# An attention and expert layer on 8 cores: keys, own tokens, output weights and second expert weights laid out in HBM so that the rows of one partition stand together

## The chip, the cores and the metric

One Trainium2 chip, all 8 of its cores. Each core runs the same program on its own share of the tokens; nothing passes between the cores. The metric is the device time in microseconds of the slowest core.

## The reference

Two blocks in a row, on x of shape (2, 1024, 128), float32:

```python
x = x + layernorm(attention(layernorm(x), Wq, Wkv, null_kv, Wout))
x = x + layernorm(experts(layernorm(x), gate_w, w1, w2, w3, sw1, sw2, sw3))
```

The attention has 16 heads of 64 that share one set of keys, which are the values as well (`kv = x @ Wkv`, with one null key ahead of it), with a causal mask. The experts are 8 gated ones with a hidden width of 352, of which each token takes the best two, and a shared one with a hidden width of 192: `silu(x @ a) * (x @ c) @ b`.

## The kernel before

A core holds 256 queries (its own tokens, every fourth of one batch row) and all 1024 keys of that row. The order of `x_keys` is made on the host: each tile of 128 rows begins with the core's own 32 tokens. Every product is made in parts of a high and a low piece, so that each float32 operand is rounded first (ScalarE) and the rest taken next (VectorE or GpSimd).

**The loads** are all issued by SyncE in one list written out by hand (lines 433 to 456): the keys in three transfers, of tiles 0 and 1, of 2 and 3, and of 4 to 7 (L434), then `wide_f` (L436: the identity, Wkv, the gate weights and a few constants), the first quarter of Wq (L437), `wide_b` (L438: bf16 masks), the rest of Wq (L439), the first chunk of the up weights (L456), the own tokens `x_own` (L442), `wout` (L443), `select` (L444), three more chunks of up weights, the shared down weights `sw2` (L448) and the experts' down weights `w2` (L449). After that SyncE waits for buffers to come free. In this kernel the keys, own tokens, `wout` and `w2` stand in HBM so that each partition of the destination takes several separate rows of 128 floats (512 B): 2, 2 and 4 rows for the three key transfers, 2 for `x_own`, 8 for `wout`, 22 for `w2`.

**The opening stage**, with which the change has to do:

- TensorE has nothing to compute yet and runs 24 products of constants (`keep_warm`, L950, called at L955).
- VectorE clears some buffers, then takes the statistics of the keys (`statistics`, L1267) in three parts, one for each transfer: part 0, part 1, `aggregate(0, HK)` for tiles 0 to 3, part 2, and then the scales and the normalized tiles `xn` (L1288). Part 2 stands ahead of the scales of the first half in VectorE's order, so what it waits for delays them as well.
- ScalarE takes the square root of the first half's variances (L552), waits for `wide_f`, rounds Wkv (L614), normalizes tile 2 (L609), takes the second half's square root, waits for the first quarter of Wq (L618), rounds it (L619), and normalizes tile 6.
- TensorE waits for `wide_f`, then transposes the tiles 0 to 7 in order (L960), two of which (2 and 6) come from ScalarE; then it projects the keys (`keys_of`, L965), for which it has also waited for `wide_b`.

After that come the queries and, for each quad of heads, row maxima (L794), scores (L837, L841), exponentials on ScalarE (L662, L669) and the weighted sums (L893); GpSimd adds up the probabilities and rounds expert weights. Then the output projection, the two norms, the expert stage (L1098, L545) and the store. `wout` is first read by VectorE at L1314, together with the own tokens at L1316, and `w2` by ScalarE at L594.

The lines of the loads that are touched:

```python
for loaded, (t0, t1) in zip(keys_loaded, KEYS_AT_A_TIME):
    sp.dma_start(xk_sb[:, t0:t1, :], x_keys[t0 * P:t1 * P, :].rearrange("(t p) d -> p t d", p=P)
                 ).then_inc(loaded, 16)
```

Of the kernel before, what the change touches and what calls it, by code (L numbers as in the profile page):

```python
# [15 lines left out]
P = 128  # L16
# [6 lines left out]
def pieces_of_hidden(experts, hid, shared_hid):  # L23

    shared = [(c, min(P, shared_hid - c), None) for c in range(0, shared_hid, P)]
    pieces = shared[:1]  # L30
    owners = []
    for c in range(0, experts * hid, P):
        owner = (c // hid, (c + P - 1) // hid)

        if owner[0] != owner[1] or owner not in owners:
            owners.append(owner)
        pieces.append((shared_hid + c, P, len(owners) - 1))
    return pieces + shared[1:]
# [23 lines left out]
def sandwich_layer(nc, x_own, x_keys, wq, wide_f, wide_b, wout, w_up, sw2, w2, select, out):  # L62
# [3 lines left out]

    TOK, D = x_own.shape
    N = x_keys.shape[0]  # L70
    DH = 64
    HEADS = wq.shape[1] // DH
    QH = 4
# [1 line left out]
    PAIRS = HEADS // 2  # L75
    KB = N // P
    STRIDE = N // TOK
    TB = TOK // P
    GQ = P // QH
    E = select.shape[0] - DH  # L80
    UNITS_UP = w_up.shape[2]
    SHID = sw2.shape[0]
    HID = w2.shape[0] // E
    K_SCALE = float(DH) ** -0.5
    assert D == P and DH == 64 and N == 2 * CH and TB == 2 and GQ * KB == TOK and KB == 8

    PIECES = pieces_of_hidden(E, HID, SHID)
    NPC = len(PIECES)
    SHARED = [i for i, (_, _, gate) in enumerate(PIECES) if gate is None]
    gated = {i: n for n, i in enumerate(i for i in range(NPC) if i not in SHARED)}  # L90
    GATES = select.shape[1]
# [26 lines left out]
    def total(parts):  # L118
        return sum(QH * (t1 - t0) for _, t0, t1 in parts)
# [32 lines left out]
    for g in range(KB):  # L152
        seen = P * (g + 1) + 2
        n = -(-seen // CH)
# [55 lines left out]
    with ExitStack() as ctx:  # L210
        def sb(name, shape, dt=F32):
            return ctx.enter_context(nc.sbuf_tensor(name, shape, dt))

        def sem(name):
            return ctx.enter_context(nc.semaphore(name))

        x_sb, xk_sb = sb("x_sb", [P, TB, D]), sb("xk_sb", [P, KB, D])
        xn = sb("xn", [P, KB, D])
        xo_hi, xo_lo = sb("xo_hi", [P, TOK], F32R), sb("xo_lo", [P, TOK], F32R)

        early = sb("early", [P, 2, N + HEADS * DH], F32R)
        (xk_hi, wq_hi), (xk_lo, wq_lo) = [(early[:, i, 0:N], early[:, i, N:]) for i in range(2)]
        stats, mv = sb("stats", [P, KB, 6]), sb("mv", [P, KB, 2])
# [10 lines left out]
        wkv_hi, wkv_lo = sb("wkv_hi", [P, 2 * DH], F32R), sb("wkv_lo", [P, 2 * DH], F32R)  # L234
        kf = sb("kf", [DH, N + 2])
        keys_both = sb("keys_both", [P, 2, N + 2], F32R)
# [14 lines left out]
        wout_sb = sb("wout_sb", [P, PAIRS, D])  # L251
# [17 lines left out]
        down_w = sb("down_w", [P, NPC, D])  # L269
# [4 lines left out]
        keys_pieces = keys_both[:].rearrange("p i n -> p (i n)")[:, 0:2 * N].rearrange("p (i d) -> p i d", d=D)  # L274
        BEHIND = min(NPC - 1, early_pieces.shape[1] - NPC)
        assert BEHIND + keys_pieces.shape[1] >= NPC and all(rows == P for _, rows, _ in PIECES[:-1])

        def down_low_part(i0, i1):
# [15 lines left out]
        own_loaded, keys_loaded = sem("own_loaded"), [sem(f"keys_loaded{n}") for n in range(len(KEYS_AT_A_TIME))]  # L294
        wide_loaded, masks_loaded = sem("wide_loaded"), sem("masks_loaded")
        wq_loaded, wq_rest_loaded = sem("wq_loaded"), sem("wq_rest_loaded")
        sel_loaded, sel_ready, wout_loaded = sem("sel_loaded"), sem("sel_ready"), sem("wout_loaded")
# [80 lines left out]
        def chunk(c):  # L378
            return slice(c * CW, (c + 1) * CW)
# [42 lines left out]
        @block.sync  # L422
        def _(sp):
            def move_queries(q):

                sp.wait_ge(q_high, 2 * (q + 1))
                if q >= 2:

                    sp.wait_ge(scores_ready, start[q - 1])
                sp.dma_start(q_hi[0:DH, q % 2, :].bitcast(F32), q_split[0:DH, q % QB, :].bitcast(F32)  # L430
                             ).then_inc(q_moved[q - 1], 16)

            for loaded, (t0, t1) in zip(keys_loaded, KEYS_AT_A_TIME):
                sp.dma_start(xk_sb[:, t0:t1, :], x_keys[t0 * P:t1 * P, :].rearrange("(t p) d -> p t d", p=P)  # L434
                             ).then_inc(loaded, 16)
            sp.dma_start(wide_sb[:], wide_f).then_inc(wide_loaded, 16)  # L436
            sp.dma_start(wq_raw[:, 0:QW], wq[:, 0:QW]).then_inc(wq_loaded, 16)  # L437
            sp.dma_start(wideb_sb[:], wide_b).then_inc(masks_loaded, 16)  # L438
            sp.dma_start(wq_raw[:, QW:], wq[:, QW:]).then_inc(wq_rest_loaded, 16)  # L439
            for c in range(NCHUNK):  # L440
                if c == 1:
                    sp.dma_start(x_sb[:], x_own.rearrange("(t p) d -> p t d", p=P)).then_inc(own_loaded, 16)  # L442
                    sp.dma_start(wout_sb[:], wout.rearrange("(p k) n -> k p n", k=P)).then_inc(wout_loaded, 16)  # L443
                    sp.dma_start(sel_raw, select.rearrange("e g n -> e (g n)")).then_inc(sel_loaded, 16)  # L444
                if c == NRAW:
                    for i in SHARED:
                        c0, rows, _ = PIECES[i]
                        sp.dma_start(down_w[0:rows, i, :], sw2[c0:c0 + rows, :]).then_inc(down_loaded, 16)  # L448
                    sp.dma_start(down_w[:, min(gated):max(gated) + 1, :], w2.rearrange("(i p) d -> p i d", p=P)  # L449
                                 ).then_inc(down_loaded, 16)  # L450
                if c == NRAW + 2:
                    move_queries(1)
                if c >= NRAW:

                    sp.wait_ge(up_low, c - NRAW + 1)
                sp.dma_start(wu_raw[:, c % NRAW, :, :], w_up[:, :, chunk(c)]).then_inc(up_loaded[c], 16)  # L456
            for q in range(2, QUADS):
                move_queries(q)
            for t in range(TB):
                sp.wait_ge(result_ready, t + 1)  # L460
                sp.dma_start(out[t * P:(t + 1) * P, :], result[:, t, :]).then_inc(stored, 16)
            sp.wait_ge(stored, 16 * TB)
# [1039 lines left out]
```

## Time and profile before

| What | us |
|---|---|
| median of 3 runs | 129.35 (129.09 to 129.54) |
| the profiled execution, its own time | 130.24 |
| its span on the slowest core (core 2) | 128.4 |
| spans of the other seven cores | 124.8 to 128.0 |
| TensorE busy on core 2 | 116.6 (91%) |
| VectorE / ScalarE / GpSimd busy on core 2 | 90.9 / 77.4 / 79.9 |
| HBM read by a core | 7.15 MB |
| DMA packets of a core | 6703, of which 5596 are of 512 B to 2 KB |

The span runs from a core's first to its last instruction; the execution's own time has 1.8 us more, which lie around it. All times of the rows are counted from the start of the span of the core that is named. A DMA's time to landing is counted from its issue by SyncE. The DMA share is the mean busy share of a core's 16 DMA engines; a share over 1 means that packets of one engine overlap. The granted clock (PEclk) is the part of TensorE's full clock of 2.4 GHz that it was given: 1.00 is 2.4 GHz, 0.50 is 1.2 GHz.

### The profile page before, as it was taken

The numbers are of one execution on the slowest core, as the hardware profiler recorded it, in microseconds if no ns is written. First come the engines' busy times: TensorE is split into PE (matmuls) and PEld (weight loads), VectorE is DVE, ScalarE is ACT, GpSimd is POOL, SyncE is SP. The second block draws the span as 40 slices with busy tenths as digits, with TensorE's granted clock in tenths as the row PEclk, the third lists the DMA queues.
The fourth block names the chain that finished last, engine by engine and source line by source line (L and its number), as shares of the span: only waits on it lengthen the run. The fifth ranks groups of instructions, "written<-read, shape, count | busy, mean of one in ns | idle before, by whom it ended". The sixth has DMA issues, their size and how long they took to land.

```text
span 128.4 us, 2343 instructions; the slowest of 8 cores (124.8 to 128.4 us)
## 1 busy us (share of the span) xinstructions
PE 116.6 (91%) x788; PEld 83.7 (65%) x788; DVE 90.9 (71%) x251; ACT 77.4 (60%) x166; POOL 79.9 (62%) x82
## 2 busy tenths in 40 slices
PE   6966999999887999999999999999989999999970
PEld 2324846677563676546654566779479999988950
DVE  5539278877878476875656995766548588999923
ACT  4017497756366848215866335065759799965581
POOL 6003574098998489991889809239190599957800
PEclk9999599999999999999999999999999999999999
DMA  3889999827204160030000000000000000000001
GB/s 75 145 251 276 202 229 316 239 37 226 82 0 120 20 190 0 0 84 0 0 5 0 0 0 0 8 0 0 0 5 0 0 0 0 5 3 0 0 0 41
DMA packets 6703, 8.21 MB, mean 64 GB/s; under 512 B 412, under 2 KB 5596, under 8 KB 6692
## 3 DMA queue, kind: packets, MB, share of 16 engines
q1 hardware_dynamic: 6692, 8.07, 25.0%
q8 instruction: 6, 0.10, 0.3%
q14 instruction: 5, 0.04, 0.1%
HBM read 7.15 MB, written 0.13 MB: 57 GB/s over the span
## 4 chain that ended last, share of the span: by engine, by line
PE 58%; POOL 11%; DVE 10%; issue 7%; DMA 5%; ACT 4%; POOLq 1%; SPq 1%; DVEq 0%
POOL probs L545 11%; PE o_ps L893 11%; PE misc L794 8%; PE scores L841 7%; PE scores L837 6%; DMA xk_sb<-x_keys 5%; PE scores L1098 4%; PE misc L893 3%; PE misc L808 2%; DVE misc L1188 2%; PE misc L779 2%; DVE q_hi L1213 2%; PE misc L941 2%; PE scores L865 2%; PE scores L950 1%
## 5 line engine op out<-in xcount | busy, mean ns | idle before, releaser
L419 POOL TENSOR_TENSOR psums<-psums,probs 128x512 f32<-128x512 f32 (+6 forms) x27 | 29.9, 1106 | 11.1 <-ACT probs L669 5.0
L669 ACT ACTIVATE probs<-scores 128x512 f32<-128x512 f32 (+3 forms) x20 | 15.2, 767 | 13.2 <-PE scores L865 7.3
L545 POOL TENSOR_TENSOR probs<-probs,comb_wide 128x256 f32<-128x256 f32 x22 | 18.5, 872 | 6.6 <-ACT comb_wide L740 4.5
L1188 DVE CUSTOM_DVE_ANT_0 misc<-misc,wideb_sb 128x258 f32<-128x258 f32 (+2 forms) x32 | 14.6, 470 | 9.5 <-PE misc L794 9.4
L480 POOL TENSOR_TENSOR wu_lo<-wu_raw,wu_hi 128x752 fp32r<-128x752 f32 x8 | 14.3, 1787 | 3.4 <-ACT wu_hi L584 3.4
L837 PE MATMUL scores<-q_split,keys_both 128*128 128x512 f32 (+3 forms) x48 | 15.9, 363 | 0.0
L841 PE MATMUL scores<-q_hi,keys_both 128*128 128x512 f32 (+3 forms) x48 | 15.1, 354 | 0.7 <-DVE q_hi L1213 0.6
L1404 DVE TENSOR_TENSOR q_split<-probs,q_hi 128x256 fp32r<-128x256 f32 (+1 forms) x24 | 14.9, 642 | 1.2 <-ACT q_hi L728 1.2
L1192 DVE TENSOR_REDUCE m_part<-misc 128x1 f32<-128x384 f32 (+2 forms) x24 | 12.9, 552 | 0.8 <-PE misc L794 0.7
L794 PE MATMUL misc<-keys_both,q_split 128*128 128x258 f32 (+5 forms) x42 | 11.6, 361 | 0.6 <-DVE m_part L1188 0.6
L893 PE MATMUL o_ps<-probs,v_sb 128*64 128x256 f32 (+6 forms) x108 | 12.0, 352 | 0.0
L728 ACT ACTIVATE q_hi<-probs 128x256 fp32r<-128x256 f32 (+1 forms) x24 | 9.6, 417 | 3.0 <-POOL probs L545 3.0
L662 ACT ACTIVATE psums<-scores 128x512 f32<-128x512 f32 (+1 forms) x6 | 4.4, 740 | 11.1 <-PE scores L865 7.2
L841 PEld LDWEIGHTS scores<-q_hi,keys_both 128*128 128x128 f32 x48 | 8.9, 188 | 3.0 <-issue 1.6
L1098 PE MATMUL scores<-xo_hi,wu_hi 128*128 128x256 f32 (+1 forms) x46 | 9.6, 290 | 0.8 <-DVE probs L1398 0.4
L1398 DVE TENSOR_TENSOR probs<-xk_sb,scores 128x256 f32<-128x256 f32 (+1 forms) x23 | 9.2, 410 | 1.4 <-ACT xk_sb L717 1.4
L837 PEld LDWEIGHTS scores<-q_split,keys_both 128*128 128x128 f32 x48 | 8.6, 188 | 1.9 <-issue 0.8
L893 PEld LDWEIGHTS o_ps<-probs,v_sb 128*64 128x64 f32 x108 | 6.5, 136 | 4.7 <-issue 2.9
L794 PEld LDWEIGHTS misc<-keys_both,q_split 128*128 128x128 f32 x42 | 6.6, 189 | 4.3 <-issue 2.4
L950 PE MATMUL misc<-key_scale 128*128 128x512 bf16 x27 | 8.5, 482 | 1.0 <-POOL eps_sb L469 1.0
L717 ACT ACTIVATE xk_sb<-scores 128x256 f32<-128x256 f32 (+1 forms) x23 | 8.6, 381 | 1.1 <-DVE probs L1398 0.8
L1098 PE MATMUL scores<-xo_hi,wu_lo 128*128 128x256 f32 (+1 forms) x46 | 9.1, 279 | 0.0
(195 smaller groups left out, 263.6 us busy)
## 6 DMA issues: line engine op xcount, KB each, us to landing
wu_raw<-w_up SPq DMA_DIRECT2D x8, 376.0 KB, 6.2
q_hi<-q_split SPq DMA_DIRECT2D x3, 256.0 KB, 4.8
wout_sb<-wout SPq DMA_DIRECT2D x1, 512.0 KB, 9.9
heads_out<-select SPq DMA_DIRECT2D x1, 504.0 KB
psums<-wq SPq DMA_DIRECT2D x1, 384.0 KB, 7.1
xk_sb<-x_keys SPq DMA_DIRECT2D x2, 128.0 KB, 3.0
xk_sb<-x_keys SPq DMA_DIRECT2D x1, 256.0 KB, 6.8
wideb_sb<-wide_b SPq DMA_DIRECT2D x1, 168.5 KB, 6.5
```

The costliest lines, as they stand in the source:

```text
L419: eng.tensor_tensor(acc, acc, probs[:, step_no[s] % NPB, off:off + w], ALU.add).then_inc(summed, 1)
L480: pool.tensor_tensor(wu_lo[:, :, chunk(c)], wu_raw[:, c % NRAW, :, :], wu_hi[:, :, chunk(c)].bitcast(F32), ALU.subtract).then_inc(up_low, 1)
L545: pool.tensor_tensor(hidden[0:rows, i % NH, :], hidden[0:rows, i % NH, :], comb_wide[0:rows, gate, :], ALU.mult).then_inc(scaled, 1)
L669: done = act.activation(probs[:, step_no[s] % NPB, 0:total(parts) - first], step_cols(s)[:, first:total(parts)], ACT.Exp)
L794: mm = pe.matmul(bank[:, 0:n], queries_now[:, g * P:(g + 1) * P], k_hi[:, c0:c0 + n], start=True, stop=True)
L837: pe.matmul(dst, k_hi[:, kb * P:(kb + 1) * P], q_split[:, q % QB, cols], start=first, stop=False, skip_group_check=True)
L841: return pe.matmul(dst, k_lo[:, kb * P:(kb + 1) * P], q_hi[:, par, cols], start=False, stop=True, skip_group_check=True)
L893: mm = pe.matmul(bank[odd * DH:(odd + 1) * DH, dst], v_sb[:, kb, :], parity_of(src, odd), start=kb == 0 and (t0 == 0 or q == QUADS - 1), s ...
L1098: mm = pe.matmul(up_bank(i)[0:rows, m, :], weights[:, m, c0:c0 + rows], tokens[:], start=m == 0 and weights is wu_hi and tokens is xo_hi, ...
L1188: dve.tensor_tensor_reduce(out=bank, in0=bank, in1=maskn[:, 3 * P + 2 - n:], scale=1.0, scalar=LOWEST, op0=ALU.add, op1=ALU.max, accum_out ...
L1192: dve.tensor_reduce(part, bank, AX_X, ALU.max).then_inc(unit_max, 1)
L1404: dve.tensor_tensor(hidden_lo[0:rows, i % NHS, :], hidden[0:rows, i % NH, :], hidden_hi[0:rows, i % NHS, :].bitcast(F32), ALU.subtract).th ...
```

## The change

The host writes four of the inputs in another order, `rows_together`: all that one partition takes from a tensor stands in one row. The loads read this layout, and the program's sizes, which came from the old shapes, come from the new ones. The values that land, their places in SBUF, the order of issue, the number of transfers and their semaphores are the same. `sw2`, Wq, `select` and the up weights keep their layout.

```diff
-    TOK, D = x_own.shape
-    N = x_keys.shape[0]
+    TOK, D = out.shape
+    N = x_keys.shape[1] // D * P
...
-    HID = w2.shape[0] // E
+    HID = w2.shape[1] // D * P // E
...
-                sp.dma_start(xk_sb[:, t0:t1, :], x_keys[t0 * P:t1 * P, :].rearrange("(t p) d -> p t d", p=P)
+                sp.dma_start(xk_sb[:, t0:t1, :], x_keys[:, t0 * D:t1 * D].rearrange("p (t d) -> p t d", d=D)
...
-                    sp.dma_start(x_sb[:], x_own.rearrange("(t p) d -> p t d", p=P)).then_inc(own_loaded, 16)
-                    sp.dma_start(wout_sb[:], wout.rearrange("(p k) n -> k p n", k=P)).then_inc(wout_loaded, 16)
+                    sp.dma_start(x_sb[:], x_own.rearrange("p (t d) -> p t d", d=D)).then_inc(own_loaded, 16)
+                    sp.dma_start(wout_sb[:], wout.rearrange("k (p n) -> k p n", n=D)).then_inc(wout_loaded, 16)
...
-                    sp.dma_start(down_w[:, min(gated):max(gated) + 1, :], w2.rearrange("(i p) d -> p i d", p=P)
+                    sp.dma_start(down_w[:, min(gated):max(gated) + 1, :], w2.rearrange("p (i d) -> p i d", d=D)
...
+    def rows_together(a):
+
+        return np.ascontiguousarray(a.reshape(-1, P, a.shape[1]).transpose(1, 0, 2).reshape(P, -1))
...
-        "wide_f": None, "wide_b": None, "wout": np.asarray(L0_attn_Wout),
+        "wide_f": None, "wide_b": None, "wout": rows_together(np.asarray(L0_attn_Wout)),
...
-            "x_own": np.ascontiguousarray(x[b, c::per]), "x_keys": x[b, order], **same,
+            "x_own": rows_together(x[b, c::per]), "x_keys": rows_together(x[b, order]), **same,
```

`w2` goes through `rows_together` in the same way.

## Rows read from the trace of the kernel before

**Rows 1.** Page, the chain that ended last, share of the span by line.

```profile
POOL probs L545 11%; PE o_ps L893 11%; PE misc L794 8%; PE scores L841 7%; PE scores L837 6%; DMA xk_sb<-x_keys 5%; PE scores L1098 4%; PE misc L893 3%; PE misc L808 2%; DVE misc L1188 2%; PE misc L779 2%; DVE q_hi L1213 2%; PE misc L941 2%; PE scores L865 2%; PE scores L950 1%
```

**Rows 2.** Spans of the cores and mean granted TensorE clock.

```profile
core 2: 128.4 us, clock 0.987
...
core 4: 124.8 us, clock 0.998
core 5: 127.0 us, clock 0.987
core 6: 128.0 us, clock 0.976
core 7: 124.9 us, clock 0.992
```

**Rows 3.** Chain of core 2 in order of time: start us, us, what.

```profile
1.74 6.82 DMA xk_sb<-x_keys
...
8.58 0.87 DVE stats L1267 x4
...
12.47 0.76 PE scores L965
```

**Rows 4.** Timeline, VectorE's third statistics on cores 4, 5 and 7: start us, us.

```profile
5.80 0.87 DVE L1267 BATCH_NORM_STATS2 stats<-xk_sb 128x6 f32<-128x128 f32 x4
...
7.18 0.87 DVE L1267 BATCH_NORM_STATS2 stats<-xk_sb 128x6 f32<-128x128 f32 x4 [1.61 <-DMA xk_sb<-x_keys]
...
6.26 0.87 DVE L1267 BATCH_NORM_STATS2 stats<-xk_sb 128x6 f32<-128x128 f32 x4
```

**Rows 5.** Page, DMA issues of core 2: count, KB each, us to landing.

```profile
xk_sb<-x_keys SPq DMA_DIRECT2D x1, 256.0 KB, 6.8
...
wide_sb<-wide_f SPq DMA_DIRECT2D x1, 136.5 KB, 6.8
...
down_w<-w SPq DMA_DIRECT2D x1, 0.5 KB, 13.0
```

**Rows 6.** DMA of core 4 between 11.0 and 11.5 us: packets, queue.

```profile
DMA packets 309, 0.17 MB, mean 331 GB/s; under 512 B 5, under 2 KB 309, under 8 KB 309
...
q1 hardware_dynamic: 309, 0.17, 107.7%
```

**Rows 7.** Stretches of core 2, then core 4: engines busy, PEclk, DMA share, GB/s.

```profile
2.00:3.00 1.00, 1.00 (x4) 0.30 (x2) 0.80 (x1) 0.22 (x2) 0.75 (x1) 1.00 1.08 211
8.00:9.00 1.00, 0.62 (x3) 0.10 (x1) 0.42 (x3) 0.00 (x0) 0.00 (x0) 1.00 1.02 365
9.00:10.00 1.00, 0.00 (x0) 0.00 (x0) 0.96 (x10) 0.69 (x3) 0.00 (x0) 1.00 0.93 292
13.00:14.00 1.00, 1.00 (x4) 0.73 (x3) 0.74 (x2) 0.84 (x2) 0.08 (x1) 0.50 1.08 220
...
2.00:3.00 1.00, 1.00 (x4) 0.30 (x2) 0.80 (x1) 0.23 (x2) 0.75 (x1) 1.00 0.75 212
```

**Rows 8.** Timeline, TensorE on core 7, its opening stage.

```profile
0.97 8.20 PE L950 MATMUL misc<-key_scale 128*128 128x512 bf16 x24 [0.97 <-POOL eps_sb L469]
...
9.02 1.20 PE L960 MATMUL scores<-wide_sb,xn 128*128 128x128 f32 x8
...
10.39 0.47 PE L965 MATMUL scores<-early,wkv_hi 128*128 128x512 f32 x1 [0.18 <-ACT early L570]
```

**Rows 9.** Timeline, TensorE's first key projection on cores 4 and 5.

```profile
10.19 0.47 PE L965 MATMUL scores<-early,wkv_hi 128*128 128x512 f32 x1
...
11.07 0.62 PE L965 MATMUL scores<-early,wkv_hi 128*128 128x512 f32 x1
```

**Rows 10.** Timeline, ScalarE on core 2 (first) and core 4: waits for weights.

```profile
9.04 0.31 ACT L614 ACTIVATE wkv_hi<-wide_sb 128x128 fp32r<-128x128 f32 x1 [2.94 <-DMA wide_sb<-wide_f]
...
8.76 0.42 ACT L619 ACTIVATE early<-psums 128x256 fp32r<-128x256 f32 x1 [1.10 <-DMA psums<-wq]
```

**Rows 11.** First readers on core 2: w2 in the timeline, then wout by its line.

```profile
61.77 1.05 ACT L594 ACTIVATE early<-down_w 128x1024 fp32r<-128x1024 f32 x1
...
L1314 DVE TENSOR_REDUCE w_sum<-wout_sb x1: 1220/1220/1220, 40.9 to 40.9; 128x8 f32<-128x1024 f32 x1
```

More of the change, by code:

```diff
@@ L1449 @@
             select[half + owner, g, np.arange(P)] = 1
+    def rows_together(a):
+        return np.ascontiguousarray(a.reshape(-1, P, a.shape[1]).transpose(1, 0, 2).reshape(P, -1))
     same = {
         "wq": np.asarray(L0_attn_Wq),
-        "wide_f": None, "wide_b": None, "wout": np.asarray(L0_attn_Wout),
+        "wide_f": None, "wide_b": None, "wout": rows_together(np.asarray(L0_attn_Wout)),
         "w_up": np.ascontiguousarray(np.stack([side_by_side(L0_ffn_sw1, L0_ffn_w1),
                                                side_by_side(L0_ffn_sw3, L0_ffn_w3)], axis=1)),
-        "sw2": np.asarray(L0_ffn_sw2), "w2": np.asarray(L0_ffn_w2).reshape(E * HID, D), "select": select,
+        "sw2": np.asarray(L0_ffn_sw2), "w2": rows_together(np.asarray(L0_ffn_w2).reshape(E * HID, D)), "select": select,
     }
```

## The prediction, written before the change was run

> **What bounds the kernel now.** I read the chain of the slowest core first, by line [rows 1]. Most of it is TensorE, GpSimd and VectorE work that the change leaves alone. One link is a transfer: the keys, 5% of the span. No other load has a share there, so of the four re-laid tensors only the keys can matter directly.
>
> Next the spans of the cores [rows 2]. Cores 4 and 7 end at 124.8 and 124.9 us, core 2 at 128.4, all with the same program: 3.5 us lie between them, and the metric is the slowest. The chain in order of time shows where that comes from [rows 3]. Core 2's third key transfer is issued at 1.74, takes 6.82 us, and VectorE's third statistics start at 8.58; the first key projection starts 3.89 us later, at 12.47. On cores 4, 7 and 5 the same statistics start at 5.80, 6.26 and 7.18 [rows 4] and the projection at 10.19, 10.39 and 11.07 [rows 8, 9]. From that projection to the end of the span it takes 124.8 - 10.19 = 114.6 us on core 4 and 124.9 - 10.39 = 114.5 on core 7, but 115.9 on both core 2 (128.4 - 12.47) and core 5 (127.0 - 11.07). So a late core loses twice: by the late start, and by 1.35 us after it. The second loss is the clock. On core 2 the granted clock is 0.50 (1.2 GHz) in 13 to 14 us, after a TensorE that was idle from 8.6 to past 10 (0.00 busy in 9 to 10) [rows 7]. Core 5's projection has the long form as well, 0.62 us against 0.47.
>
> **The keys.** They are 4 x 128 x 2 x 512 B = 524 KB in 1024 pieces of 512 B. After: 128 + 128 + 128 = 384 pieces, of 1024, 1024 and 2048 B. What a piece costs: in a stretch where nearly all packets are short, 309 packets kept 16 engines busy at 107.7% for 0.5 us [rows 6], 1.077 x 16 x 500 / 309 = 28 ns, so 1024 of them are 28.7 us, 1.8 us on each of 16 engines. Longer packets move 365 GB/s at a share of 1.02 against 331 at 1.08 [rows 6, 7]; at that rate the same bytes take 1.8 x (331 / 1.077) / (365 / 1.02) = 1.5 us. The gain from the rate alone is thus **0.3 us**, and this is the lower bound of the part.
>
> But 1.8 us of packets do not explain a landing 6.8 us after the issue [rows 5]. In 2 to 3 us cores 2 and 4 moved the same bytes (211 and 212 GB/s), at a share of 1.08 on core 2 and 0.75 on core 4 [rows 7]: packets stood still in the engines, and a transfer lands with its last engine. An engine held up has 64 pieces of keys to get through before, 24 after. How much of the hold-up goes with the pieces no row shows. Upper bound: the third statistics can't start before the first two parts and the aggregation are through, which on core 4 is 5.80, so core 2 can gain 8.58 - 5.80 = 2.8 us. I take 2.1 to 2.4, between the bounds and near the upper one, because cores 4 and 7 get there already with full descriptor counts and only need not be held up; core 2's statistics then start at 6.3, as core 7's do.
>
> **What is late next.** By its statistics alone the projection on core 2 would start at 6.3 + 3.89 = 10.2. Three other waits stand beside it. The 24 warm-up products: on core 7 they run to 9.17 by the model, the transposes follow at 9.02 with no idle time, and the projection at 10.39 [rows 8]. `wide_f` and the first quarter of Wq, which SyncE issues behind the keys on the same queue: core 2's ScalarE got `wide_f` at 9.04 and waited 2.94 us for it, core 4's got Wq at 8.76 after 1.10 us [rows 10] and projected 1.43 us later, at 10.19. `wide_f` landed 6.8 us after its issue, as the keys did [rows 5], so I expect it to move with them; if it stayed at 9.04, ScalarE's chain behind it (as from 8.76 on core 4, with one rounding and one tile more, near 1.2 us) would give 9.04 + 1.2 + 1.43 = 11.7, a gain of 0.8. I take 10.5: core 7's value with 0.1 for whichever of the three is last. The start then gains 12.47 - 10.5 = **2.0 us**.
>
> **The clock.** If TensorE goes from its warm-up into the transposes without the idle stretch of 9 to 10 us, the 1.35 us need not be lost. Core 6 also has a low mean clock (0.976) [rows 2], and eight cores have eight chances to be caught somewhere. I count half: **0.7 us**; ends 0 and 1.35.
>
> **The other three tensors.** `x_own` has 128 pieces for 256, `wout` 128 for 1024, `w2` 128 for 2816. `wout` is first read at 40.9 and `w2` at 61.77 [rows 11], while `w2` landed 13.0 us after an issue near 14.4 [rows 5]; the own tokens are read behind `wout`. Cost and gain: nothing. Their cover is over 20 us of attention; were it gone, `w2` would be worth some us. They are issued after everything the opening waits for, so they can't speed it. On SyncE the chunks of up weights and the move of the queries are queued behind them and can only go out earlier; what SyncE then waits for is GpSimd's rounding, which is untouched.
>
> **Sum** against the profiled execution: 130.24 - 2.0 - 0.7 = 127.5. The median, 129.35, lies 0.9 below that execution, as its slowest core will have been less late than core 2 here. The end value does not hang on that: it is built from where the cores stop being held by keys, 1.8 + 114.6 + 10.5 = 126.9 with no low clock and 128.2 with it. I forecast **127.5** in the median too, and for this case 126.6 to 128.5.
>
> **Rivals.**
> 1. *The pieces were not what held the keys* (22%). The same bytes come through the same engines, and a first packet that stands still does so whatever its length; only the 0.3 us is won, on a core that is slowest by chance. For it: the share of 1.08 at 211 GB/s on core 2 with the same pieces as core 4. Against: a held-up engine still has its remaining pieces to run. This includes that source and destination rows are not joined into long pieces at all; then packets stay at 6703. Time 129.35 - 0.3 = 129.05, or 129.35.
> The Trainium skill, page "DMA: Bandwidth & Descriptors", section "Specifications", puts the smallest transfer for line rate at 512 B. By that rule pieces of 512 B are already good enough, the 0.3 us shrinks to nothing, and the change would give this rival's time.
> 2. *Slower: the start of the keys gets worse* (13%). Before, the first transfer reads a whole block of 128 KB; after, each of the three takes a stripe out of all 524 KB. If packets stand still at a first touch of a region, as those in core 2's stretch of 2 to 3 us did, the first transfer now meets all of them and the third comes behind it. It decides if the third transfer lands later than 8.56 on the slowest core; one more hold-up of the size between cores 4 and 5 (7.18 - 5.80 = 1.4) costs 129.35 + 1.4 = 130.8.
> 3. *The clock takes it back* (10%). The cores start earlier, but one of eight is still caught at 1.2 GHz, or more than once, with the start improved by the 0.8 us of an unmoved `wide_f`: 129.35 - 0.8 = 128.6.
>
> **The numbers.** Forecast 55%, at 127.5. The range takes in rival 3 and most of rival 1: 126.6 to 129.5; outside are rival 2 and the far edges. A measurement of this kernel can tell 0.3% (0.39 us) from no change. Faster: the forecast, rival 3 and 3 in 100 of rival 1, 0.68. Within: 17 in 100 of rival 1. Slower: rival 2 and the last 2 in 100 of rival 1, 0.15.
>
> **What would show it.** Right: the packets fall from 6703 by at least 640 for the keys, 128 for `x_own` and 896 for `wout`; the third statistics start before 6.5 on every core; the warm-up products end and the transposes begin without a gap; the projection is at 10.2 to 10.7 on all cores; no granted clock of 0.50 before 15 us; from the projection to the end still 114.5 us. Wrong: keys landing as spread as before (5.8 to 8.6) would mean rival 1, a first landing later than 3.8 rival 2. If the keys come early but ScalarE still waits until 9 us for `wide_f`, the gain stops at 0.8 us. If the end moves and the opening doesn't, the reasoning is wrong altogether.

## The result and the profile after

The change makes the kernel 1.2% faster: ratio 0.988, interval 0.986 to 0.991, medians of 20 runs 128.50 against 129.62 us. The profiled execution took 128.35 us for 130.24, and its slowest span is 126.6 for 128.4. Ratios and their intervals go by executions in the chip's faster state, while the mean spans below leave out only the five executions of over 135 us, in which one die ran slower throughout.

The page of the kernel after, its slowest core (core 2): packets, the chain by line, DMA issues.

```profile
DMA packets 4463, 8.21 MB, mean 65 GB/s; under 512 B 412, under 2 KB 3676, under 8 KB 4324
...
POOL probs L545 11%; PE o_ps L893 11%; PE misc L794 8%; PE scores L841 8%; PE scores L837 7%; PE scores L1098 4%; DMA xk_sb<-x_keys 3%; PE misc L893 3%; PE misc L808 2%; DVE misc L1188 2%; PE misc L779 2%; DVE q_hi L1213 2%; PE misc L941 2%; PE scores L865 2%; PE scores L950 1%
...
xk_sb<-x_keys SPq DMA_DIRECT2D x1, 256.0 KB, 4.4
```

Against 6703 packets, and a third key transfer of 6.8 us [rows 5]. The keys' share of the chain is 3% for 5% [rows 1].

The spans and mean clocks of all cores after:

```profile
core 0: 124.6 us, clock 0.999
core 1: 124.9 us, clock 0.991
core 2: 126.6 us, clock 0.986
core 3: 125.5 us, clock 0.977
core 4: 124.8 us, clock 0.999
core 5: 126.4 us, clock 0.976
core 6: 124.9 us, clock 0.990
core 7: 126.4 us, clock 0.986
```

To be set beside rows 2. There are still two kinds of cores, near 124.8 and near 126.4, with core 3 at 125.5 between them. The timelines of core 2 and then core 3 show that it is no longer the keys that part them:

```profile
0.98 8.28 PE L950 MATMUL misc<-key_scale 128*128 128x512 bf16 x24 [0.98 <-POOL eps_sb L469]
...
6.04 0.87 DVE L1267 BATCH_NORM_STATS2 stats<-xk_sb 128x6 f32<-128x128 f32 x4
...
9.09 1.04 PE L960 MATMUL scores<-wide_sb,xn 128*128 128x128 f32 x8
10.47 0.47 PE L965 MATMUL scores<-early,wkv_hi 128*128 128x512 f32 x1 [0.34 <-POOL early L476]
...
5.34 0.84 DVE L1267 BATCH_NORM_STATS2 stats<-xk_sb 128x6 f32<-128x128 f32 x4
...
9.20 0.47 PE L965 MATMUL scores<-early,wkv_hi 128*128 128x512 f32 x1
```

On core 2 the third statistics are at 6.04 for 8.58 [rows 3], and the warm-up products run straight into the transposes, with no idle stretch. Core 3 projects its keys first of all cores, at 9.20, and still ends at 125.5: 116.3 us later, where cores 0, 1, 4 and 6 take 114.6 or 114.7. The difference is a low clock in another place. Stretches of core 3, then of core 2 (columns as in rows 7):

```profile
16.00:17.00 1.00, 0.70 (x3) 0.25 (x3) 0.94 (x4) 0.96 (x5) 0.55 (x1) 1.00 0.98 183
17.00:18.00 1.00, 1.00 (x4) 0.87 (x5) 0.97 (x4) 0.18 (x2) 0.20 (x1) 0.68 1.15 259
18.00:19.00 1.00, 1.00 (x5) 0.87 (x4) 0.64 (x3) 0.00 (x0) 0.00 (x0) 0.50 1.08 342
...
35.00:36.00 1.00, 0.30 (x2) 0.10 (x2) 0.59 (x3) 1.00 (x3) 0.91 (x2) 1.00 0.58 78
36.00:37.00 1.00, 0.79 (x4) 0.37 (x3) 0.87 (x2) 1.00 (x1) 0.84 (x1) 1.00 0.78 265
37.00:38.00 1.00, 0.96 (x3) 0.37 (x3) 0.97 (x2) 0.04 (x1) 0.84 (x4) 0.83 0.12 42
38.00:39.00 1.00, 1.00 (x9) 0.71 (x9) 0.97 (x2) 0.70 (x1) 1.00 (x2) 0.50 0.00 0
```

TensorE falls to 1.2 GHz within 17 to 18 us on core 3 (and on core 5), and within 37 to 38 us on core 2 (and core 7). Ahead of it lies a microsecond in which it was busy 0.70 (core 3, directly before) or 0.30 (core 2, with one of 0.79 between). Such a microsecond does not always bring a fall: cores 0, 1, 4 and 6 are busy 0.69 or 0.70 in 17 to 18 us as well, as core 5 is, and keep the full clock. Core 4:

```profile
17.00:18.00 1.00, 0.69 (x3) 0.25 (x3) 0.94 (x4) 0.96 (x5) 0.01 (x1) 1.00 1.08 365
```

What it waited for ahead of the second place, core 2's TensorE timeline:

```profile
33.85 0.87 PE L893 MATMUL o_ps<-probs,v_sb 128*64 128x256 f32 x8
35.70 0.39 PE L802 MATMUL misc<-wide_sb,m_all 128*8 128x128 f32 x2 [0.98 <-DVE m_all L1199]
```

### The profile page after: what moved, and what is told of

It reads as the page before. It is cut to its first block, busy times and chain, and to the rows that moved or that the text cites. A ratio compares the mean times of both kernels' runs of the same rounds, so it can differ in the third digit from the quotient of the medians.

```text
span 126.6 us, 2342 instructions; the slowest of 8 cores (124.6 to 126.6 us)
## 1 busy us (share of the span) xinstructions
PE 116.7 (92%) x788; PEld 83.6 (66%) x788; DVE 91.0 (72%) x251; ACT 77.6 (61%) x166; POOL 79.8 (63%) x82
## 4 chain that ended last, share of the span: by engine, by line
PE 59%; POOL 12%; DVE 12%; issue 7%; ACT 4%; DMA 3%; POOLq 1%; SPq 0%; DVEq 0%
POOL probs L545 11%; PE o_ps L893 11%; PE misc L794 8%; PE scores L841 8%; PE scores L837 7%; PE scores L1098 4%; DMA xk_sb<-x_keys 3%; PE misc L893 3%; PE misc L808 2%; DVE misc L1188 2%; PE misc L779 2%; DVE q_hi L1213 2%; PE misc L941 2%; PE scores L865 2%; PE scores L950 1%
## 5 line engine op out<-in xcount | busy, mean ns | idle before, releaser
L841 PE MATMUL scores<-q_hi,keys_both 128*128 128x512 f32 (+3 forms) x48 | 15.6, 363 | 0.7 <-DVE q_hi L1213 0.6
L893 PE MATMUL o_ps<-probs,v_sb 128*64 128x256 f32 (+6 forms) x108 | 12.5, 362 | 0.0
L950 PE MATMUL misc<-key_scale 128*128 128x512 bf16 x27 | 9.1, 510 | 1.0 <-POOL eps_sb L469 1.0
```

Source lines behind the costliest of these rows:

```text
L841: return pe.matmul(dst, k_lo[:, kb * P:(kb + 1) * P], q_hi[:, par, cols], start=False, stop=True, skip_group_check=True)
L893: mm = pe.matmul(bank[odd * DH:(odd + 1) * DH, dst], v_sb[:, kb, :], parity_of(src, odd), start=kb == 0 and (t0 == 0 or q == QUADS - 1), s ...
```

## The experiments

Each ran in five rounds against the kernel before. The slowest of eight cores is a coarse measure, as one unlucky core sets it. So the table also has the mean over all cores and executions of a core's span, as a difference to the kernel before in the same rounds (interval from the scatter of the executions), and the share of cores whose mean clock is below 0.9885, which in the profiled executions are those with a stretch at 1.2 GHz before the last microseconds. Landing: the third key transfer in the profiled execution, mean and latest of the eight cores. Old order: a transfer reads one stretch, and a partition's rows lie far apart in it. Stripes: all keys of a partition stand in one row, as in the change, and a transfer reads a part of each row. Blocks: each transfer has a stretch of its own, with a partition's rows together in it. Long: pieces of 1024 and 2048 B.

| kernel | keys in HBM | pieces | landing, us | mean span, us | low clock | ratio |
|---|---|---|---|---|---|---|
| before | old order | 1024 x 512 B | 5.2, 6.8 | 0 | 0.51 | 1 |
| after | stripes | 384, long | 4.2, 4.6 | | 0.28 | 0.988 |
| a1_keys_only | stripes | 384, long | 4.2, 5.0 | -1.30 ± 0.27 | 0.23 | 0.986 ± 0.007 |
| a2_without_keys | old order | 1024 x 512 B | 5.2, 6.2 | -0.17 ± 0.25 | 0.53 | 1.002 ± 0.003 |
| b1_block_joined | blocks | 384, long | 4.2, 4.8 | -1.18 ± 0.24 | 0.27 | 0.989 ± 0.005 |
| a3_keys_gap | stripes | 1024 x 512 B | 4.4, 5.1 | -0.99 ± 0.38 | 0.42 | 0.987 ± 0.006 |
| c2_keys_gap_again | stripes | 1024 x 512 B | 4.5, 5.3 | -0.73 ± 0.21 | 0.35 | 0.992 ± 0.003 |
| b2_pieces_256 | stripes | 2048 x 256 B | 4.7, 5.7 | -0.52 ± 0.23 | 0.38 | 0.993 ± 0.003 |
| c3_old_order_spread | old order, spread | 1024 x 512 B | 4.7, 5.1 | -0.44 ± 0.22 | 0.35 | 0.995 ± 0.003 |
| b3_block_gap | blocks | 1024 x 512 B | 4.7, 5.1 | +0.18 ± 0.25 | 0.55 | 0.997 ± 0.002 |
| c1_before_fill | old order | 1024 x 512 B | 5.2, 6.3 | -0.31 ± 0.17 | 0.24 | 0.998 ± 0.003 |
| a4_fill | stripes | 384, long | 4.3, 5.9 | -1.76 ± 0.22 | 0.00 | 0.980 ± 0.004 |
| b4_fill_warm20 | stripes | 384, long | 4.1, 5.5 | -1.55 ± 0.26 | 0.06 | 0.982 ± 0.005 |
| c4_block_joined_fill | blocks | 384, long | 4.2, 4.8 | -1.45 ± 0.15 | 0.00 | 0.982 ± 0.003 |

In all of these kernels but a1 and c1 the other three tensors are laid out as in the change. The kernel after was timed apart from these; its mean core span was 125.2, against 126.2 to 126.5 of the kernel before in the three series here. The landings are of one execution each: the layout of after has its latest at 4.6, 5.0 (a1), 5.9 (a4) and 5.5 us (b4), so a late core has become rarer, not impossible. The medians in us of the 59 executions of before and of after, a4 and c4 are 129.7, 128.4, 127.1 and 127.2.

**Which tensor: a1_keys_only, a2_without_keys.** The change made for the keys alone, or for the other three alone.

```diff
-sp.dma_start(x_sb[:], x_own.rearrange("p (t d) -> p t d", d=D))
+sp.dma_start(x_sb[:], x_own.rearrange("(t p) d -> p t d", p=P))        # a1; wout and w2 in the same way
-sp.dma_start(xk_sb[:, t0:t1, :], x_keys[:, t0 * D:t1 * D].rearrange("p (t d) -> p t d", d=D))
+sp.dma_start(xk_sb[:, t0:t1, :], x_keys[t0 * P:t1 * P, :].rearrange("(t p) d -> p t d", p=P))   # a2
```

> Only the keys are laid out anew; own tokens, output weights and second expert weights as before. Theory (only the keys wait at the start): the third key transfer lands 3.5 to 4.6 us after its issue on every core, the first key projection stands at 9.2 to 10.5 us, and the ratio to the kernel before is 0.988, within 0.003, as with the whole change. Rival (the shorter queue behind the keys, with fewer pieces of output weights and own tokens, is what frees the engines for the weights of the start): landing of wide_f and Wq stays spread over 4.0 to 6.8 us, and the ratio is 0.994 or above.

> The keys as before; own tokens, output weights and second expert weights laid out anew. Theory: the third key transfer lands anywhere from 4.0 to 6.8 us after its issue, and the ratio to the kernel before is 1.000 within 0.003. Rival: 0.994 or below.

The keys carry all of it (-1.30 us of mean span), the others nothing that can be told (-0.17 ± 0.25). a1's ratio of 0.986 is within what I had written; its landings, 3.1 to 5.0 us, spread a little further than that. With the keys alone `wide_f` and Wq land early as well, at 3.9 to 5.4 and 4.1 to 6.1 us after their issue: the shorter queue behind the keys is not what brings them.

**Piece or place: a3_keys_gap.** All laid out as in the change, but each row of the keys has 512 unread bytes behind it, so rows can't be joined.

```diff
-x_keys[:, t0 * D:t1 * D].rearrange("p (t d) -> p t d", d=D)
+x_keys.rearrange("p (t e) -> p t e", e=2 * D)[:, t0:t1, 0:D]
```

> The whole change, but each row of the keys is followed in HBM by 512 B that are not read, so that the keys go in 1024 pieces of 512 B again, in the new order of addresses. Theory (the number of pieces holds the keys back): the third transfer lands 4.0 to 6.8 us after its issue as before the change, ratio to before 1.000 within 0.004. Rival (the order of addresses did it: each partition's rows close together): it lands by 4.6 us and the ratio is 0.988 to 0.991.

My theory fell. Its page, packets and third key transfer:

```profile
DMA packets 5103, 8.21 MB, mean 65 GB/s; under 512 B 412, under 2 KB 4444, under 8 KB 4964
...
xk_sb<-x_keys SPq DMA_DIRECT2D x1, 256.0 KB, 5.1
```

640 packets more than after, all of them keys, as many as before the change; and the kernel is still faster than before. The rival that I had written, landed by 4.6 us, was not met in full either: four of eight cores are at 4.7 to 5.1.

**b1_block_joined, b3_block_gap.** The other two corners. The host writes the keys in three blocks, one for each transfer, so that a transfer reads one unbroken stretch again; b1 has long pieces, b3 has the gap of a3.

```diff
-x_keys[:, t0 * D:t1 * D].rearrange("p (t d) -> p t d", d=D)
+x_keys[t0 * P:t1 * P, :].rearrange("(p t) d -> p t d", p=P)            # b1
+x_keys[t0 * P:t1 * P, 0:D].rearrange("(p t) d -> p t d", p=P)          # b3, rows of 2 * D on the host
```

> The whole change, but the keys stand in three blocks, one for each transfer, so that a transfer again reads one unbroken stretch of HBM (128, 128 and 256 KB), in long pieces of 1024, 1024 and 2048 B. Theory A (the addresses of the old layout held the transfer back, not the number of pieces: the eight partitions that one DMA engine serves now lie 1 to 4 KB apart and not in one row of 4 KB, or each partition's rows are near each other): undecided between the stripes and the nearness of a partition's rows; if the stripes over all 524 KB did it, the mean span of the cores is 126.4 as before. Theory B (long pieces or a partition's rows near each other suffice): mean span of the cores 125.2 to 125.5, share of cores with a low clock before the end 0.25 to 0.45, ratio 0.986 to 0.992.

> Blocks as in b1, pieces of 512 B with 512 B unread after each, 1024 of them: neither stripes over the whole tensor nor long pieces, only a partition's rows near each other. If both things that the change brings count half each, the mean span of the cores is 126.2 to 126.5 and the ratio 0.996 to 1.000. If nearness of a partition's rows is all, 125.5 and 0.987 to 0.990.

Theory B of b1 holds: long pieces give the whole gain in blocks as in stripes (-1.18, -1.30), and with them no effect of the place can be told. Short pieces in blocks give nothing in the mean span (+0.18), and 0.3% in the slowest core. But b3 differs in one more thing than the place of its rows: SyncE takes longer to issue it. SyncE's timeline on core 3 of before, of b3 and of after:

```profile
0.74 1.46 SPq L434 DMA_DIRECT2D xk_sb<-x_keys  x3
2.24 0.50 SPq L436 DMA_DIRECT2D wide_sb<-wide_f  x1
...
0.74 1.94 SPq L434 DMA_DIRECT2D xk_sb<-x_keys  x3
2.73 0.60 SPq L436 DMA_DIRECT2D wide_sb<-wide_f  x1
...
0.74 1.33 SPq L434 DMA_DIRECT2D xk_sb<-x_keys  x3
2.11 0.43 SPq L436 DMA_DIRECT2D wide_sb<-wide_f  x1
```

In b3 the third key transfer is issued 0.35 us later than before the change (2.09 for 1.74), and `wide_f` 0.5 us later. Counted from its issue, b3's third transfer landed in 4.7 us on average, 0.5 us sooner than before and as soon as in b2. So b3 does not show that short pieces in blocks are slow to arrive: the late issue takes back most of what the landing gains (its third statistics start at 6.8 us in the mean of the cores, for 7.0 before). b3's expectation for equal shares (126.2 to 126.5, 0.996 to 1.000) was met in numbers, but that is luck: shares don't add, as b1 has the full gain with one of the two, and the longer issue stood in no theory.

**b2_pieces_256.** Twice the pieces of the kernel before, in stripes.

```diff
+x_keys.rearrange("p (t h e) -> p t h e", h=2, e=D)[:, t0:t1, :, 0:D // 2]
```

> The whole change, but each half row of the keys (256 B) is followed by 256 B that are not read: 2048 pieces of 256 B, twice as many as in the kernel before. If the number of pieces matters at all, the third key transfer lands past 5 us after its issue on most cores, the mean span of the cores is 126.5 or more and the ratio to before 1.00 or above. If only the place of the rows matters, it is as with gaps of 512 B: mean span 125.5, ratio 0.987 to 0.990.

```profile
DMA packets 6127, 8.21 MB, mean 65 GB/s; under 512 B 2460, under 2 KB 5468, under 8 KB 5988
...
xk_sb<-x_keys SPq DMA_DIRECT2D x1, 256.0 KB, 5.2
```

On the slowest core's page the transfer took 5.2 us, and 3.9 to 5.7 over the cores: past 5 us on three of eight, not on most. The ratio, 0.993, is between the two that I had written. Doubling the count costs some 0.3 us of mean span against a3 and c2 (-0.52 against -0.99 and -0.73), which is no more than their intervals, but even 2048 pieces are faster than the 1024 of before. If the count has a price, it is a part of what was lost before and not the whole.

**c2_keys_gap_again, c3_old_order_spread.** a3 once more, and the old order with each row 4 KB behind the last.

```diff
-x_keys[t0 * P:t1 * P, :].rearrange("(t p) d -> p t d", p=P)
+x_keys[t0 * P:t1 * P, 0:D].rearrange("(t p) d -> p t d", p=P)          # c3, rows of 8 * D on the host
```

> The kernel of a3 once more (pieces of 512 B in stripes), beside c3 on one chip. If a3 was no accident: mean span of the cores 125.4 to 125.7, ratio 0.986 to 0.992. If it was, 126.2 to 126.5 and 0.996 to 1.000, and then the length of the pieces is the cause alone.

> The keys in the old order of rows and in 1024 pieces of 512 B, but each row stands 4 KB behind the one before it, so that a transfer reads from a stretch eight times as long. The other tensors as in the change. Theory now (many short reads out of one dense stretch of HBM are slow, and either long pieces or a wide spread cures it): mean span of the cores 125.4 to 125.7, third key transfer 3.4 to 5.1 us. Rival (it is the order: a partition's rows near each other, for which b3 already speaks against): mean span 126.3 or more, ratio 0.996 to 1.002.

a3 repeats (-0.73, ratio 0.992). c3 is at -0.44 us and 0.995: rows set apart by unread bytes help by themselves, with order and length of the pieces as before. Its difference to c2, 0.3 us, is hardly clear of the noise. Its landing is within what I had written, its mean span of 125.7 just at the edge. By landing from issue the layouts with short pieces fall in two groups: 5.2 us where the rows stand one directly behind the other in the old order (before, a2, c1), and 4.4 to 4.7 us in all the others (a3, c2, b2, c3, b3). All of these have unread bytes behind each piece. Whether the gaps or the wider stretch do it is not shown: c3's rows stand 4 KB apart and b3's 1 KB, and both land in 4.7 us.

**a4_fill.** The change with products of constants where TensorE waits.

```diff
             for i in range(U):
+                if i in (5, 8):
+                    keep_warm(1, scores[:, 0, 0, :])
                 maximum_unit(0, i)
...
-                pe.wait_ge(m_ready, q + half + 1)
                 bank = take(("mt", q, half))
+                if q == 1:
+                    keep_warm(3, bank)
+                pe.wait_ge(m_ready, q + half + 1)
```

> The whole change, with two more products of constants between the row maxima of the first quad and three in the wait for the maxima of the second quad (34.9 to 35.7 us on core 2). Theory (what is left over the best cores is the clock, granted 0.50 from 17.4 or 37.7 us on four of eight cores): fewer cores show a low clock after 15 us, the slowest span falls from 126.6 to 125.3, ratio to before 0.979. Rival (a chance of every core, whatever TensorE does there): as many low stretches as with the change, and the fills cost 0.2 to 0.6 us, ratio 0.989 to 0.993.

Ratio and clocks are as the theory had it; the slowest span of the profiled execution is 126.2, not 125.3. Its spans and clocks:

```profile
core 0: 126.2 us, clock 0.998
core 1: 124.5 us, clock 0.989
core 2: 125.0 us, clock 1.000
core 3: 124.4 us, clock 1.000
core 4: 125.0 us, clock 0.993
core 5: 124.7 us, clock 0.999
core 6: 125.2 us, clock 0.991
core 7: 123.7 us, clock 0.999
```

In 6 executions of 8 cores not one has a mean clock below 0.9885; the ratio to before is 0.980. Core 0 is slow at a clock of 0.998: its keys landed 5.9 us after their issue and its projection stands at 11.50, with the usual 114.7 us behind it. So what is left here is a late start, which the fills don't touch. The fill of the wait, core 4's TensorE (lines are shifted by the edit):

```profile
34.58 0.82 PE L952 MATMUL misc<-key_scale 128*128 128x512 bf16 x3
35.62 0.39 PE L804 MATMUL misc<-wide_sb,m_all 128*8 128x128 f32 x2 [0.23 <-DVE m_all L1203]
```

These three end while VectorE is still at its maxima, 0.23 us before TensorE can go on, so they cost nothing. Which of the two places of the fills is needed no run tells apart.

**c1_before_fill.** The same edit to the kernel before.

> The kernel before with the fills of a4 and nothing else. It parts the two gains. If the start of the keys and the clock after 15 us are separate, the low stretches from 17 to 20 us and from 37 us go and those from 11 to 13 us stay where the keys are late: mean span of the cores 126.0, share of cores with a low clock 0.3 to 0.4 for 0.55, ratio 0.994 to 0.998. If the fills carry the whole gain by themselves, ratio 0.980 to 0.984 as a4.

0.998: between nothing and 0.5%, though the share of low clocks goes from 0.45 to 0.24, lower than the 0.3 to 0.4 that I had written. The mean span falls by 0.31. The low stretches that stay are those behind late keys; core 5, whose keys landed 6.3 us after their issue:

```profile
8.00:9.00 1.00, 0.00 (x0) 0.00 (x0) 0.93 (x5) 0.46 (x2) 0.00 (x0) 1.00 0.87 257
9.00:10.00 1.00, 0.11 (x1) 0.14 (x1) 0.96 (x9) 0.75 (x3) 0.00 (x0) 1.00 1.01 272
10.00:11.00 1.00, 0.64 (x4) 0.34 (x3) 0.97 (x5) 0.40 (x2) 0.45 (x1) 0.84 0.99 268
11.00:12.00 1.00, 0.88 (x5) 0.75 (x5) 0.72 (x4) 1.00 (x4) 0.34 (x1) 0.50 1.16 285
```

In the metric the two give more together than apart, 0.980 for 0.988 and 0.998, by about as much as the intervals allow; c4 has 0.982. In the mean span they add up (-1.1 to -1.3 and -0.31 for -1.45 to -1.76). I take it that the slowest core is late if either fault is left.

**b4_fill_warm20, c4_block_joined_fill.** a4 with 20 warm-up products for 24 (`WARM = (20, 3, 3, 8)`), and b1 with the fills.

> The change with the fills of a4, and 20 products of constants at the start for 24. Theory (on cores where the keys are in early the warm-up is now what the transposes wait for, 8.9 to 9.1 us on cores 1, 2, 6 and 7 of the change): the transposes start up to 0.9 us earlier there, the best cores end at 123.8 for 124.6 to 124.9, the slowest gains 0.1 to 0.3 us; ratio 0.978. Rival (the clock needs them): TensorE is idle ahead of the transposes where the keys are not in by 6 us, a low clock in 10 to 15 us comes back on one core in ten or more, ratio 0.984 to 0.990.

> b1 (three blocks, long pieces) with the fills of a4: the two best steps together. Mean span of the cores 124.6, low clock on fewer than one core in twenty, ratio 0.978 to 0.981. If blocks and stripes differ by nothing, it equals a4 (0.980).

b4 shows the rival that was written, and the theory only in part: its earliest transposes start at 7.00 for 7.71 in a4, but its best cores end at 123.7 and 124.0, and a4's best, with 24 products, at 123.7 too. In the profiled execution core 4, with keys that landed 5.3 us after their issue, sat idle ahead of its transposes and got 1.2 GHz from 11 us. In sum it is no better than a4 (0.982, low clock on 0.06). c4 is the same as a4 within the intervals, at 0.982 just outside the 0.978 to 0.981 that I had written. I would keep a4; of the two layouts either will do.

## Why the prediction was right, and where not

- *Only the keys matter; the other three are hidden.* Shown, by a1 and a2. On the profile of after their chain share is nil as well. For `w2` the count was misread: by the page the packets fall by 2240, which is 640 for the keys, 128 for `x_own`, 896 for `wout` and 576 for `w2`. So `w2` came in 704 packets before, not in 2816; on core 4 of before, 257 packets carried 0.52 MB in 22 to 24 us, 2 KB each. As `w2` is read late, nothing hung on it.
- *The start.* Statistics at 6.3 and projection at 10.5 on core 2, a gain of 2.0 us: measured 6.04 and 10.47. Core 2 was the latest of its execution, though. In the mean of the eight cores the projection comes at 10.1 for 11.0, 0.9 us earlier. The third statistics start at 5.34 to 6.31 on all cores, before 6.5 as I had written, and `wide_f` moves with the keys (3.6 to 4.4 us for 4.0 to 6.8). Warm-up is what the transposes wait for next on cores 1, 2, 6 and 7: their projections stand at 10.22 to 10.47. "10.2 to 10.7 on all cores" missed on four, which are earlier, down to 9.20.
- *The reason given for it failed.* "An engine held up has 64 pieces of keys to get through before, 24 after": a3 and c2 have 64, b2 has 128, and all are faster than before. Length of pieces is sufficient (b1), but not needed. What was lost before went with short pieces that stand directly one behind the other; why they land late stays open. Keys landed early as forecast, but the count of pieces is at most a part of why: a3 and c2 give 0.99 and 0.73 us of the 1.2 to 1.3 with as many pieces as before. The prediction also had no term for SyncE, which issues the three transfers in 1.33 us for 1.46.
- *The clock.* 0.7 us was to come back on the slowest core. In the profiled execution nothing did: from projection to end core 2 took 116.1 us for 115.9. "No granted clock of 0.50 before 15 us" held; "from the projection to the end still 114.5 us" failed on four of eight cores. This is the size that was off: 130.24 - 2.0 would be 128.2, and 128.35 was measured; the median came to 128.5, not 127.5. The term was too large: 17 of 19 executions of the kernel after have a low clock on their slowest core, and the two without any low core took 127.03 and 127.34. The prediction's own end values, 126.9 without a low clock and 128.2 with it, were near both. It is the mechanism of rival 3, the clock taking part back, on top of a start that gained in full on core 2, where rival 3 had counted 0.8. That rival 3's time, 128.6, is nearer to the measured one than the forecast is luck in that term. I had counted the low clock as a result of late keys and looked for it only where they stand; core 6, whose mean of 0.976 is below core 2's 0.987 [rows 2], I did not follow to where its clock fell. Low clocks did become rarer (0.28 of cores for 0.51), so the mean core gained more than the late start alone.
- *Rival 1 and the rule beside it.* Its time (129.05) did not come, but its doubt was right in part: a3 and c2 gained with as many pieces as before. What was argued for it, a share of 1.08 at 211 GB/s on the late core 2, is by itself no sign of late keys: core 0 of the kernel after has a share of 1.03 at 174 GB/s in its 2 to 3 us, and its keys landed in 4.3 us. The Trainium skill, "DMA: Bandwidth & Descriptors", "Specifications", puts the smallest transfer for line rate at 512 B; here pieces of 512 B landed in 5.2 us on average in the old layout and in 4.4 or 4.5 in stripes, pieces of 1 to 2 KB in 4.2, and pieces of 256 B, below the line, in 4.7. These are times to landing and not rates, so they don't test the line itself. They do decide against what rival 1 drew from it: pieces at the line were not good enough in the old layout, and the size of a piece alone does not order these kernels.
- *Rival 2.* The first statistics start at 3.82 to 3.85 on all cores, when VectorE is through with its clearing, as before: stripes did not slow the first transfer to where it is seen. Something of the rival is there beneath it: the median landing of the first two transfers is 3.2 us in the mean of the cores for 2.9 before, and 2.6 in the blocks of b1. c3 and a3 read from wider stretches still and are faster than the kernel before.

## What to carry to other kernels

Lay out what a kernel waits for at its start so that one partition's part is one piece; for the tensors here that are read tens of microseconds later it brought nothing. When layouts are compared, look at the time of issue beside the time to landing, as an access pattern can make the issue itself longer (b3). With eight cores read all eight: a gain on the late core is soon capped by whichever core is unlucky in another place. Where TensorE waits for another engine, see whether a low clock follows, and fill the wait with products that end before it does.

## What the runs showed of the hardware that was not expected

- The same 524 KB in 1024 pieces of 512 B: the third transfer landed 5.2 us after its issue where the rows stand directly one behind the other in the old order, 4.7 in blocks with gaps (b3) and with rows 4 KB apart (c3), and 4.4 or 4.5 in stripes with gaps (a3, c2). Why is not settled.
- SyncE took 1.33 us to issue the three key transfers with long pieces (after, b1), 1.46 with short ones (before, a3, c2, c3), 1.53 with pieces of 256 B (b2) and 1.94 in b3, whose pieces are as many as those of a3. All that stands behind them in the queue is issued later by as much.
- Waits of TensorE of under a microsecond (0.98 us at 34.7, busy 0.70 in 16 to 17) came ahead of a granted clock of 0.50, on some cores of an execution and not on others with the same program and times within a microsecond. Five short products of constants took its share from 0.28 to 0.00 of cores.
- One such low stretch of some 3 us costs a core 1.3 to 1.7 us of its span here (115.9 to 116.3 for 114.6 from projection to end): 1.3 where it begins near 11 to 13 us, 1.7 at 17 to 20, 1.4 at 37 to 39. One was longer, from 37 to 44 us on core 1 of a1, and that core took 117.7 us.
